# Turning half of the attention probabilities by DMA in seven of sixteen tiles, with a new order of heads and new listed orders

### What does this kernel compute?

```
x = layernorm(x + attention0(x))   # 32 heads of 16, 8 KV heads, rotary, causal softmax
x = layernorm(x + ffn0(x))         # int4 weights (GPTQ), 512 -> 1376 -> 512, silu gate
x = layernorm(x + hydra(hydra(gelu(x @ w_down)), ...) @ w_up ...)   # sequential scan over the batch axis
x = layernorm(x + ffn1(x))         # int4 weights, 512 -> 1792 -> 512, silu gate
```

### What does the change do?

For u in PT_DMA, the units of tiles 3, 6, 7, 12, 13, 14 and 15 whose head has h % 4 in (0, 2), the transposes on PE are replaced. `p_hi` (ACT) copies `Pe` to float16 in a staging buffer `stp` (three of them), `p_lo` subtracts it from `Pe`, on POOL for tiles 13 to 15 and on DVE for 3, 6, 7 and 12, and SP issues one DMA transpose of both parts (`pt`) into the buffer from which `pv` reads. These buffers (`pt`, six of them) replace `pth` and `ptl`. All other units go as before. Head h now uses KV head `group_of_head(h)`, with the projection's columns read in another order, so that the two heads which share a block of q use different KV heads; each KV head is then staged once, `kT` has 8 blocks in place of 16, `tk1` falls away, and `dk` moves half the columns. `k_lo` stands ahead of `q_lo` and `dk` ahead of `dq`. The ranks of ffn0's halves are new, and so are many assumed durations; `place` now treats the DMA queue as one server and takes a different latency for each engine.

```
+NPT, NST = 6, 3
+PT_TILES, PT_HEADS = (3, 6, 7, 12, 13, 14, 15), (0, 2)
+LO_POOL = (13, 14, 15)
...
+def group_of_head(h):
+    return NKV // 2 * (h % 2) + h // 2 // NREP
...
+PT_DMA = [u for u in range(NUNIT) if UNITS[u][0] in PT_TILES and UNITS[u][3] % 4 in PT_HEADS]
+PT_PE = [u for u in range(NUNIT) if u not in PT_DMA]
...
-STAGE = ("tq0", "tq1", "tk0", "tk1")
+STAGE = ("tq0", "tq1", "tk0")
...
-        A("ACT", "exp", u, 200 * g + 0.75 * c, [("nmax", u), ("ptr", u - 2) if u >= 2 else None], u - 1)
-        A("PE", "ptr", u, 110 * c // P, [("exp", u), ("ptl", u - 2) if u >= 2 else None], u + 2.1)
-        A("ACT", "pth", u, 170 + 0.84 * c, [("ptr", u), ("pv", u - 3) if u >= 3 else None], u)
-        A("DVE", "ptl", u, 150 + 1.07 * c, [("pth", u)], u)
+        A("ACT", "exp", u, 130 + g * (145 + 0.8 * w), [("nmax", u), ("p_lo" if u - 2 in PT_DMA else "ptr", u - 2) if u >= 2 else None], u - 1)
+        m = PT_NO[u]
+        if u in PT_DMA:
+            A("ACT", "p_hi", u, 170 + 0.8 * c, [("exp", u), ("pt", PT_DMA[m - NST]) if m >= NST else None], u)
+            if t in LO_POOL:
+                A("POOL", "p_lo", u, 200 + 1.95 * c, [("p_hi", u)], u)
+            else:
+                A("DVE", "p_lo", u, 250 + 1.12 * c, [("p_hi", u)], u)
+            ready = A("SP", "pt", u, 300 + 3.5 * c, [("p_lo", u), ("pv", u - NPT) if u >= NPT else None], u)
+        else:
+            A("PE", "ptr", u, 110 * c // P, [("exp", u), ("ptl", PT_PE[m - 2]) if m >= 2 else None], u + 2.1)
+            A("ACT", "pth", u, 170 + 0.84 * c, [("ptr", u), ("pv", u - NPT) if u >= NPT else None], u)
+            ready = A("DVE", "ptl", u, 150 + 1.07 * c, [("pth", u)], u)
...
+            if e == "SP":
+                queue = max(queue, t + SP_ISSUE.get(name[0], 450)) + ns
+                end = queue + LANDING
...
-SLACK, GAP = 150, 0
+SLACK = {"PE": 500, "ACT": 40, "DVE": 40, "POOL": 40, "SP": 150}
+LANDING = 1400
+LAP = {"PE": 0, "ACT": 120, "DVE": 120, "POOL": 100}
-SP_ISSUE = {"w0": 2000, "w1c": 1300, "w1s": 850, "weights_a": 4500, "weights_b": 1700, "w1_load": 700, "x1_store": 450, "x1_load": 450, "dq": 1500, "dk": 1500}
+SP_ISSUE = {"w0": 2000, "w1c": 1300, "w1s": 850, "weights_a": 4500, "weights_b": 1700, "w1_load": 700, "x1_store": 450, "x1_load": 450, "pt": 900, "dq": 1900, "dk": 1200}
-FFN0_AT = [(-20, 165), (90, 131), (135, 226), (260, 265), (265, 377), (373, 604), (374, 568), (568, 898)]
+FFN0_AT = [(99, 111), (115, 158), (158, 215), (230, 273), (334, 409), (394, 695), (647, 652), (366, 544)]
...
+        def sp_turn(sp, u):
+            _, _, w, _, g = UNITS[u]
+            c, at = w * g, u % NPT
+            low_made(sp, sem, u)
+            if u >= NPT:
+                sp.wait_ge(sem("pv"), u - NPT + 1)
+            sp.dma_start_transpose(out=pt[:, at, 0:2 * c].rearrange("p (a n) -> p a n", n=P), in_=stp[:, PT_NO[u] % NST, 0:2 * c]).then_inc(sem(f"ld_pt{PT_NO[u] % NST}"), 16)
...
+        def probabilities_lo(engine, name, u):
+            _, _, w, _, g = UNITS[u]
+            c, n = w * g, PT_NO[u] % NST
+            engine.wait_ge(sem("p_hi"), PT_NO[u] + 1)
+            engine.tensor_tensor(stp[:, n, c:2 * c], Pe[:, u % 2, 0:c], stp[:, n, 0:c], ALU.subtract).then_inc(sem(f"p_lo_{name}"), 1)
...
             if kind == "exp":
                 act.wait_ge(sem("nmax"), u + 1)
-                if u >= 2:
-                    act.wait_ge(sem("ptr"), u - 1)
+                if u >= 2 and u - 2 in PT_DMA:
+                    low_made(act, sem, u - 2)
+                elif u >= 2:
+                    act.wait_ge(sem("ptr"), PT_NO[u - 2] + 1)
...
-                pe.matmul(ps[:, bank, :], xT[:, k, :], wqkv[:, k, 0:512], start=(k == 0), stop=(k == KD - 1))
+                pe.matmul(ps[:, bank, :], xT[:, k, :], wqkv[:, k, 0:512].rearrange("p (v h c) -> p h v c", v=2, c=HD), start=(k == 0), stop=(k == KD - 1))
...
             if kind == "pv":
-                pe.wait_ge(sem("ptl"), u + 1)
+                if u in PT_DMA:
+                    pt_turned(pe, sem, u)
+                else:
+                    pe.wait_ge(sem("ptl"), PT_NO[u] + 1)
```

More of the change, by code:

```diff
@@ L174, with low_made, pt_turned, w1_landed @@
 NC1 = len(CH1)
+PT_DMA = [u for u in range(NUNIT) if UNITS[u][0] in PT_TILES and UNITS[u][3] % 4 in PT_HEADS]
+PT_PE = [u for u in range(NUNIT) if u not in PT_DMA]
+PT_NO = {u: n for part in (PT_DMA, PT_PE) for n, u in enumerate(part)}
+LO_NO = {u: n for x in (True, False) for n, u in enumerate(u for u in PT_DMA if (UNITS[u][0] in LO_POOL) == x)}
+def low_made(engine, sem, u):
+    engine.wait_ge(sem("p_lo_pool" if UNITS[u][0] in LO_POOL else "p_lo_dve"), LO_NO[u] + 1)
+def pt_turned(engine, sem, u):
+    engine.wait_ge(sem(f"ld_pt{PT_NO[u] % NST}"), 16 * (PT_NO[u] // NST + 1))
+def w1_landed(n):
+    return 32 * len(range(n, NC0, NPK)) + 16 if n < NPK else 16
 NLD1A, NLD1B = 12, 4
@@ L285, in way_in @@
         A("POOL", "qk", t, 2000, [("qk_s", t)], r)
-        A("ACT", "st_hi", t, 1950, [("qk", t)] + (staged(t - 1) if t else []), r)
+        A("ACT", "st_hi", t, 1750, [("qk", t)] + (staged(t - 1) if t else []), r)
+        A("POOL", "k_lo", t, 800, [("st_hi", t)], r, chain="q_lo")
         A("POOL", "q_lo", t, 2200, [("st_hi", t)], r)
-        A("POOL", "k_lo", t, 1500, [("st_hi", t)], r, chain="q_lo")
         if t not in PE_STAGED:
-            for kind, lo, free in (("dq", "q_lo", q_after(t)), ("dk", "k_lo", k_after(t))):
-                A("SP", kind, t, 4500, [(lo, t), ("score", free - 1) if free else None], r)
+            for kind, lo, free in (("dk", "k_lo", k_after(t)), ("dq", "q_lo", q_after(t))):
+                A("SP", kind, t, 4000 if kind == "dq" else DK_NS, [(lo, t), ("score", free - 1) if free else None], r)
             return
@@ L476, in place @@
         at = dict(START_AT)
+        queue = 0.0
         when = {}
@@ L541, in place @@
                 other = self.steps[x][0] != e
-                when[x] = max(when.get(x, 0.0), end + (SLACK + LATE_BY.get(x[0], 0) if other else GAP if e != "SP" else 0))
+                when[x] = max(when.get(x, 0.0), end + (SLACK[self.steps[x][0]] + LATE_BY.get(x[0], 0) if other else 0))
                 if left[x] == 0:
@@ L1147, in act_stream @@
                     act_job(act, kind, key)
-                if kind in ("exp", "pth"):
+                if kind in ("exp", "pth", "p_hi"):
                     act_attention(act, kind, key)
@@ L1726, in pe_attention @@
                     dst = ps[:, 4, (h % OG) * 64:(h % OG) * 64 + VW]
-                    for part, src in ((0, pth), (1, ptl)):
+                    for part in (0, 1):
                         for p in range(i + 1):
-                            c = x * w + p * P
-                            ins = pe.matmul(dst, src[:, u % 3, c:c + P], V[:, b % 2, token_tile(b, i, p), h // NREP, :],
+                            c = (part * g + x) * w + p * P
+                            ins = pe.matmul(dst, pt[:, u % NPT, c:c + P], V[:, b % 2, token_tile(b, i, p), group_of_head(h), :],
                                             start=(part == 0 and p == 0), stop=(part == 1 and p == i))
```

179 lines of the change are left out of this document (97 added, 82 removed).

### What did one profiled run look like?

One profiled execution on the slowest core, in us unless ns is written; L12 is line 12 of the kernel. 1 busy time (PEld: TensorE's weight loads), 2 busy tenths in 40 slices (PEclk: granted clock), 3 DMA queues, 4 the chain that ended last, 5 costly groups with the idle time before them and its releaser, 6 DMA issues.

```text
span 1491.5 us, 33019 instructions
## 1 busy us (share of the span) xinstructions
PE 1422.3 (95%) x12054; PEld 1049.3 (70%) x12054; DVE 1076.4 (72%) x2371; ACT 784.6 (53%) x1731; POOL 677.3 (45%) x867
## 2 busy tenths in 40 slices
PE   6888999999999899999999899999999999999998
PEld 3446877776777668777778577586857777676875
DVE  5877688766887768888887868685778668686121
ACT  4776778655777677767667343343323342331211
POOL 4555666675566556552111354442525262641211
PEclk8669999999999999999999999999999999999999
DMA  8754554564455453331021010360000000100000
GB/s 229 190 109 107 125 107 112 141 121 105 104 124 111 127 126 97 81 84 38 8 79 48 15 43 16 153 215 24 20 1 23 29 9 1 43 11 12 8 15 15
DMA packets 154499, 112.80 MB, mean 76 GB/s; under 512 B 73882, under 2 KB 137602, under 8 KB 153442
## 3 DMA queue, kind: packets, MB, share of 16 engines
q1 hardware_dynamic: 153100, 110.62, 28.9%
q10 hardware_dynamic: 1238, 0.07, 0.1%
HBM read 75.00 MB, written 19.92 MB: 64 GB/s over the span
## 4 chain that ended last, share of the span: by engine, by line
PE 70%; DVE 13%; SPq 4%; POOL 4%; issue 4%; DMA 3%; ACT 3%; DVEq 0%; POOLq 0%; ACTq 0%
PE ps L1645 12%; PE ps L1817 11%; PE ps L1837 8%; PE ps L1717 7%; PE ps L1660 6%; PE ps L1707 4%; PE ps L1605 4%; PE ps L1730 3%; PE ps L1632 3%; PE ps L1767 2%; DVE xraw L1419 2%; PE ps L1579 2%; PE ps L1608 2%; PE ps L1710 1%; SPq L869 1%
## 5 line engine op out<-in xcount | busy, mean ns | idle before, releaser
L1817 PE MATMUL ps<-x3h,w1gu 128*128 128x256 f16 x1792 | 299.3, 274 | 5.6 <-DVE prod L1489 3.9
L1249 DVE TENSOR_REDUCE nmax<-ps 128x1 f32<-128x384 f32 (+3 forms) x352 | 221.2, 635 | 73.9 <-PE ps L1710 70.2
L1114 ACT ACTIVATE pth<-ps 128x512 f16<-128x512 f32 (+1 forms) x352 | 196.5, 559 | 118.9 <-PE ps L1717 115.6
L1120 ACT ACTIVATE Pe<-ps,nmax 128x256 f32<-128x256 f32 (+3 forms) x512 | 246.2, 532 | 22.1 <-DVE nmax L1249 22.0
L1817 PE MATMUL ps<-x3l,w1gu 128*128 128x256 f16 x896 | 245.1, 274 | 0.0
L1244 DVE TENSOR_TENSOR ptl<-ps,pth 128x512 f16<-128x512 f32 (+1 forms) x352 | 218.0, 632 | 25.8 <-ACT pth L1114 24.0
L1717 PE MATMUL ps<-identf,Pe 128*128 128x128 f32 x1280 | 204.9, 280 | 0.6 <-ACT Pe L1120 0.4
L1817 PEld LDWEIGHTS ps<-x3h,w1gu 128*128 128x128 f16 x1792 | 176.1, 98 | 29.9 <-DVE prod L1489 5.6
L1024 POOL TENSOR_TENSOR int1l<-prod,int1h 128x256 f16<-128x256 f32 x112 | 97.1, 876 | 161.8 <-ACT int1h L1206 161.7
L1717 PEld LDWEIGHTS ps<-identf,Pe 128*128 128x128 f32 x1280 | 142.5, 144 | 31.5 <-issue 6.8
L1707 PE MATMUL ps<-kT,qT 128*128 128x256 f16 (+3 forms) x512 | 139.9, 307 | 10.5 <-ACT Pe L1120 10.2
(11 more groups left out here) (246 smaller groups left out, 3355.1 us busy)
## 6 DMA issues: line engine op xcount, KB each, us to landing
w1gu<-w_gu SPq DMA_DIRECT2D x7, 1024.0 KB, 8.9
x_dram<-xr SPq DMA_DIRECT2D x18, 256.0 KB, 2.0
xr<-in_x SPq DMA_DIRECT2D x16, 256.0 KB, 5.0
x2a<-x_dram SPq DMA_DIRECT2D x4, 1024.0 KB, 5.6
vq<-in_q1g SPq DMA_DIRECT2D x28, 128.0 KB, 2.4
vz<-in_z1g SPq DMA_DIRECT2D x28, 128.0 KB, 3.0
vs<-in_s1g SPq DMA_DIRECT2D x28, 128.0 KB, 3.4
w_gu<-vh SPq DMA_DIRECT2D x56, 64.0 KB, 1.7
```

The costliest lines, as they stand in the source:

```text
L1114: act.activation(pth[:, u % 3, 0:g * w], ps[:, 2 + u % 2, 0:g * w], ACT.Copy).then_inc(sem("pth"), 1)
L1120: ins = act.activation(Pe[:, u % 2, x * w:(x + 1) * w], ps[:, u % 2, x * w:(x + 1) * w], ACT.Exp, bias=nmax[:, u % 4, x:x + 1])
L1249: dve.tensor_reduce(nmax[:, u % 4, 0:g], ps[:, u % 2, 0:g * w].rearrange("p (g w) -> p g w", g=g), AX, ALU.max, negate=True).then_inc(sem( ...
L1817: ins = pe.matmul(ps[:, bank, piece * H2:piece * H2 + H2], w1gu[:, j // 2, 2 * piece + pw, k, cols], px[:, k, h * H2:h * H2 + H2], start=( ...
```

### How fast was the old version?

| | us |
|---|---|
| median of 3 runs | 1489.48 (1488.11 to 1490.54) |
| profiled execution | 1493.29 |
| its span in the trace | 1491.5 |
| PE busy | 1422.3 (95%) |
| DVE busy | 1076.4 (72%) |
| ACT busy | 784.6 (53%) |
| POOL busy | 677.3 (45%) |

### Did it help?

The edit saved 2.4% of the run time.

The changed kernel takes 1454.98 us in the median (1448.96 to 1458.4, 4 runs) against 1489.90 before (1488.11 to 1490.54, 4 runs), ratio 0.9763 with a 95% interval of [0.9729, 0.9797]. It is 35 us faster.

A forecast was written before the change was run, and what follows sets the result against it. PE's queue of work was taken to set the time nearly everywhere after the start. 1493.3 (profiled) - 44.0 transposes + 3 landings + 2 `xr` wait = 1454.3, with the median 3.8 lower: 1450.5, so 1451 us; range 1430 to 1480.

The forecast's parts named there:

- The price of a transpose: On PE, 400 of 1280 transposes removed at 0.11 us each: 44.0 us saved, bounds 24 and 64.
- The landings: PE waiting for `pt` transfers that land late: 3 us added, with `pv` planned 4.4 us after issue could start.
- rival D: PE waits for late `pt` landings in tiles 3, 6, 7 and 12, 1 us more per turn: 1515, chance 0.08.
- The DMA load: `pt` adds 140 us of DMA time, halved `dk` returns 21; share in tiles 3, 6, 7, 12 rises to 0.67–0.88.
- The wait for `xr<-in_x`: PE's wait for this input, 4.7 us before, grows with the fuller DMA queue: 2 us added (0 to 5).
- DVE: In tiles 3, 6, 7 and 12, `p_lo` takes 0.73 us for 512 columns: some 3 us more, hidden in idle time.
- rival A: DVE becomes the bound in tiles 3, 6, 7 and 12, losing their 24.6 us saving: 1475, chance 0.16.
- The loop through `Pe`: `exp` waiting for `p_lo` takes 2.5 us per two units, against 3.6 after the saving: fits with 1 us spare.
- Rival E: The projection's reads in runs of 16 columns go at half rate, 59 us more: 1510, chance 0.02.
- The lists: New instruction orders on all engines recover or add idle time: bounds -20 to +20 us, taken as zero.
- rival C: Attention does not end sooner; ffn0's stock is spent early and PE idles in hydra's first slab: 1489, chance 0.04.
- rival B: The new lists also close PE's gaps at 480 to 570 and 825 to 975 us: 1431, chance 0.14.

The follow-up runs named there:

- experiment 4: Kernel before, lists untouched, 112 units turning one block each on PE, so 288 transposes left out: 1470.39 us, 0.9858.
- experiment 3: Changed kernel with the same lists but its 112 DMA transposes left out, those probabilities staying unturned: 1443.3 us, 0.9685 of the kernel before.
- experiment 9: Kernel before with new order of heads and the 112 DMA turns, under old `place`, durations and ffn0 ranks: 1512.62 us, 1.0149.
- experiment 5: Kernel before with the new order of heads alone and six `pt` buffers, no DMA turns, old `place` and ranks: 1498.89 us, 1.0056.
- experiment 1: Changed kernel with no DMA turns, all 1280 transposes on PE again, all else changed: 1522.09 us, 1.0204 of the kernel before.
- experiment 6: Changed kernel without DMA turns and with the old ranks of ffn0: 1519.43 us, 1.0211 of the kernel before.
- experiment 10: As experiment 9 (DMA turns under old `place` and durations), but with the new ranks of ffn0: 1519.04 us, 1.0202 of the kernel before.

### Why was the prediction right, and where it was not?

*The price of a transpose: right, with some luck in the sum.* 0.11 us was forecast. The plain difference of busy times, 44.8 / 400, is 0.11 too, but some 6 of the 44.8 us are the clock, for which the forecast had no term; the work is 39 / 400 = 0.10, and experiment 4 gives 29.3 / 288 = 0.10. Reading the price as the distance between starts in the order of time, and not as the group's mean of 280 ns, was the step that carried the sum. It was still a price of PE time. That it reaches the end was a second claim, and experiment 4 shows that with fixed lists only two thirds of it do.

*The landings: mis-sized.* The term was 3 us. The profile has 6.8 us of such waits on PE's matmuls and 12.3 on its weight loads, and taking away the transfers gave 9 to 12 (experiment 3). The mechanism was rival D's, at 0.11 us a turn (12 / 112) where D had 1 us. I had compared the planned 4.4 us with the median landings of larger transposes and not with their tails. The forecast's own mark of 5 us of waits for `pt` was missed by either row.

*The DMA load: nearly right in share, short in sum.* Tiles 3, 6, 7 and 12, beside the earlier trace rows:

```profile
184.89:251.90 67.01, 62.69 (x679) 45.59 (x677) 55.03 (x103) 50.75 (x113) 37.69 (x56) 1.00 0.84 153
301.04:361.07 60.03, 55.72 (x559) 39.84 (x556) 47.23 (x101) 41.64 (x95) 38.12 (x59) 1.00 0.80 144
361.07:436.14 75.07, 71.09 (x697) 53.02 (x697) 62.43 (x111) 53.02 (x115) 43.95 (x63) 0.98 0.81 161
558.03:616.51 58.48, 56.61 (x569) 41.22 (x567) 47.42 (x101) 43.35 (x99) 40.63 (x59) 1.00 0.78 155
```

0.85, 0.73, 0.88 and 0.67 were forecast. Over the span the queue's share went from 28.9% to 40.0%, that is 582 - 431 = 151 us where I had 140 - 21 = 119.

*The wait for `xr<-in_x`: wrong sign.* I added 2 us to 4.7; it is 0.4 after. The fuller queue cost nothing at this place under the new lists. Under the old `place` and ranks with the same turns it is 4.6 us (experiment 9), so this wait goes by the list more than by the queue.

*ACT and POOL: right. DVE: too low.* `p_hi` takes 630 ns for 599, `p_lo` on POOL 1158 for 1197. On DVE `p_lo` takes 692 ns in the median of both forms, but 895 in the mean for 512 columns, where I had 730, and 723 for 384. All 64 take 28.6 + 23.1 = 51.7 us, against 39 for the `ptl` that they replace: 12 us more of DVE, where I had 3. Of the 64, 28 are longer than 0.65 us (384 columns) or 0.74 (512). The longest, 2503 ns, is above the bound of 1360 that I drew from the earlier trace rows. It started while POOL built `q_lo`, which also reads SBUF:

```profile
402.82 2.14 POOL L1065 TENSOR_TENSOR stq<-qk_c,stq 128x1024 f16<-128x1024 f32 x1
```

```profile
403.01 2.50 DVE L807 TENSOR_TENSOR stp<-Pe,stp 128x512 f16<-128x512 f32 x1
```

POOL ends at 404.96 and DVE 0.55 us later. The next two in length (2261 and 2181 ns) also stand behind a `q_lo`, and the 15 beside which POOL did nothing took 548 to 559 or 676 to 693 ns. This fits the rule on the shared port that the prediction weighed (the Trainium skill, SBUF — State Buffer, section "SBUF: two separate sides"), though no run isolated it. In the time it did not show as rival A has it, which would have given 1475; experiment 3 keeps all of this work and its PE idle time is near that of the kernel before.

*The loop through `Pe`.* The step to "3.6 after the saving" is wrong: (60.6 - 7.0) / 16 is 3.35 us for two units, so the margin was 0.9 us and not over 1. It did no harm. PE's waits for `Pe` are 8.6 us, 10.2 before. Tile 15 took 59.0 us in place of 60.6, with PE busy for 57.6 of them.

*The projection: right.* 662 ns in the mean after, 656 in experiment 5, 671 before; reading in runs of 16 columns costs nothing. Rival E is out.

*The lists: a term of zero that was not zero.* This is the part where I was right for an incomplete reason. The sum treated the saving on PE, the heads and the lists as independent. Experiments 1, 5, 6, 9 and 10 show that they are not: turns under the old `place` come out at 1513 with the old ranks and 1519 with the new, slower than before, outside the range and on the other side. My -20 to +20 for "new lists" took its size from the idle time already in the profile, and there was no rival in which the change of lists was the condition for the rest. That each half alone loses, and by 14 and 20 us, is shown. Why the new `place` loses without turns is not settled: of its parts (latencies for each engine, overlap of instructions, durations, the queue as a server) none was tried alone.

*Marks.* PE's idle time from 150 us on is 52.5 us (43.0 before), where I said near 40. The last `out` came at 786 us where I said 775 and before had 817. ffn1 starts at 937.7 (935 forecast, 973.6 before). The stock of ffn0 covered hydra's first slab (PE idle for 9.7 us from 825 to 975) as I argued for the forecast and against rival C. Part of rival B came too: the stages from 480 to 570 and 825 to 975 lost 5.4 us of idle time.

### What carries over to other kernels?

A matmul or transpose is priced by the distance between starts in the order of time, times the count, and then checked against the engine's busy time after. When every engine's order is written out ahead from assumed durations, a change of the work and a change of the durations are one change: take either alone and it can lose, so weigh the lists as the condition of the gain, not as noise on it. For work moved to a DMA queue, compare the plan with the tail of the landings and not with their median: here the DMA share was 0.78 to 0.84 in the tiles that had nearly all of the late ones, and 0.58 to 0.63 in those that had 0.9 us. And before a difference of busy times is called work, look at the clock at which it was spent.

### What was not expected of the hardware?

Issuing a DMA transpose from SP takes 1.23 us in the median for 1024 columns and 1.21 for 768 (1209 to 2782 ns over all), nearly the same, against 1.8 us and more for 2048. The time from issue to landing of a turn is 2.7 us at the least and 4.0 in the median; for `qT`, of twice or more the columns, the median is 4.5. 112 turns of 1024 or 768 columns raised the number of DMA packets from 154,499 to 245,120, and almost all of the new ones are under 512 bytes (73,882 before, 164,506 after).
